# Zeroing a scatter buffer from a strip in HBM, and other places for the routing steps of two attention stages

### What does this kernel compute?

```python
x = x + tanh(g_xattn[0]) * decay_summary(layernorm(x), ctx)
x = x + tanh(g_ffn[0])   * linear(layernorm(x))
x = x + tanh(g_xattn[1]) * masked_attention(layernorm(x), ctx, mask)
x = x + tanh(g_ffn[1])   * mixture_top4_of_16(layernorm(x))          # softmax router
x = x + tanh(g_xattn[2]) * attention_32_heads(layernorm(x), ctx)
x = x + tanh(g_ffn[2])   * mixture_top2_of_16(layernorm(x))          # sigmoid router
x = x + tanh(g_xattn[3]) * channel_attention_8_heads(layernorm(x), ctx)
x = x + tanh(g_ffn[3])   * mixture_top4_of_16(layernorm(x))          # sigmoid, bias, 2 of 4 groups
```

### What does the change do?

Zeros: SyncE stores a strip of 16 x 264 zeros once to HBM, waits for it at the start of the linear stage, and then issues all sixteen stores of zeros there, from HBM to HBM, one run of 16 rows for each of 128 parts. The bias rows' round trip through HBM in the masked attention moves from SyncE's queue to GpSimd's. Many heads: the choice, the count and the placement move to the end of the batch's VectorE and TensorE work, the scatters one batch later, and three ScalarE copies to later steps. Channel heads: the first group is counted and scattered one batch later, its steps are advanced at every second step only, and `bias_scores` gives way twice more.

```diff
-    def write_zeros(eng, first, end):
-        of_block = slots_in.rearrange("(t p) d -> p t d", p=P)
-        for e in range(first, end):
-            eng.dma_start(of_block[:, e * NB:(e + 1) * NB, :], xs_wide[:, 0:1, :].broadcast_to([P, NB, W])
-                          ).then_inc(zeroed, 16)
+    def write_zeros(eng):
+        of_block = slots_in.rearrange("(b p t) d -> b p (t d)", p=P, t=NB)
+        strip = io["zeros"].rearrange("(a n) -> a n", a=1).broadcast_to([P, NB * W])
+        for e in range(NE):
+            eng.dma_start(of_block[e], strip).then_inc(zeroed, 16)
...
# setup, SyncE
-                write_zeros(sp, 0, 2)
+                sp.dma_start(io["zeros"].rearrange("(a n) -> a n", a=NB // 2), flat(xs_wide[0:NB // 2])
+                             ).then_inc(strip_ready, 16)
...
# linear, SyncE
-                write_zeros(sp, 2, 7)
+                sp.wait_ge(strip_ready, 16)
+                write_zeros(sp)
...
# masked attention, SyncE
-                sp.dma_start(bias_raw, io["l2_gub"]).then_inc(b_in, 16)
-                for i in range(3):
-                    sp.wait_ge(b_parted, i + 1)
-                    sp.dma_start(bias_rows[i].rearrange("(p j) -> p j", j=NE * 2), bias_part[i]).then_inc(b_out, 16)
-                sp.wait_ge(b_out, 48)
-                sp.wait_ge(b_parted, 7)
-                sp.dma_start(gbias[0:3], bias_rows).then_inc(b_back, 16)
-                write_zeros(sp, 7, 10)
-                sp.wait_ge(b_back, 16)
...
# masked attention, GpSimd
+                pool.dma_start(bias_raw, io["l2_gub"]).then_inc(b_in, 16)
                 pool.wait_ge(b_in, 16)
...
-                pool.sem_inc(b_parted, 1)
+                for i in range(3):
+                    pool.dma_start(bias_rows[i].rearrange("(p j) -> p j", j=NE * 2), bias_part[i]).then_inc(b_out, 16)
+                pool.wait_ge(b_out, 48)
+                pool.dma_start(gbias[0:3], bias_rows).then_inc(b_back, 16)
                 root(pool, 8)
                 root(pool, 9)
+                pool.wait_ge(b_back, 16)
...
# many heads
-            scatter_in = {count_in + 2: 2, count_in + 3: 4, count_in + 4: 4, count_in + 5: 4}
+            scatter_in = {count_in + 3: 4, count_in + 4: 4, count_in + 5: 4, count_in + 6: 2}
...
                     if there(b - 3):
-                        count_and_route(b)
+                        route_logits(b)
                     if there(b + 3):
                         project(b + 3)
+                    count(b)
...
-                        if n == 0 and there(b - 1):
+                        if n == 2 and there(b - 1):
                             copy_sums(b - 1)
-                        if n == 4 and (there(b + 3) or there(b - 3)):
+                        if n == 6 and (there(b + 3) or there(b - 3)):
                             copy_x(b)
-                        if n == 6 and (there(b + 1) or there(b - 3)):
+                        if n == 7 and (there(b + 1) or there(b - 3)):
                             copy_v(b)
...
-                    route(b)
+                    if b == count_in:
+                        some(choice, None)
...
+                    if b == count_in - 1:
+                        some(choice, 3)
+                    if b > count_in:
+                        some(placement, {1: 2, 2: 3}.get(b - count_in, 1))
+                some(placement, None)
...
# channel heads
-            count_in = (11, 15)
-            scatter_in = {12: 4, 13: 6, 14: 6, 15: 20}
+            count_in = (12, 15)
+            scatter_in = {13: 6, 14: 8, 15: 22}
...
                     nc.vector.tensor_copy(counts, T[:, L + NE:L + NE + 2 * n]).then_inc(cnt_copied, 1)
+                    if g == 0:
+                        yield
...
-                        next(routing[g], None)
+                        if g or (n % 2 == 0) == (b < count_in[0]):
+                            next(routing[g], None)
...
# bias_scores
         step(nc.vector.tensor_scalar(lg[:, sl], lg[:, sl], 1.0, None, ALU.add))
+        yield
         step(nc.vector.reciprocal(lg[:, sl], lg[:, sl]))
+        yield
...
# first mixture, SyncE
-                if layer == 1:
-                    write_zeros(sp, 10, ZEROS)
```

More of the change, by code:

```diff
@@ L188, in _build @@
     zeroed = top.enter_context(nc.semaphore("zeroed"))
+    strip_ready = top.enter_context(nc.semaphore("strip_ready"))
     kv_done, kv_copied = (top.enter_context(nc.semaphore(n)) for n in ("kv_done", "kv_copied"))
     kv_stored = [top.enter_context(nc.semaphore(f"kv_stored{i}")) for i in range(5)]
-    def write_zeros(eng, first, end):
-        of_block = slots_in.rearrange("(t p) d -> p t d", p=P)
-        for e in range(first, end):
-            eng.dma_start(of_block[:, e * NB:(e + 1) * NB, :], xs_wide[:, 0:1, :].broadcast_to([P, NB, W])
-                          ).then_inc(zeroed, 16)
+    def write_zeros(eng):
[3 more added lines that the diff above has]
+            eng.dma_start(of_block[e], strip).then_inc(zeroed, 16)
     MOE = {1: dict(E=20, I=176, parts=2, k=4, E_I=704), 2: dict(E=18, I=128, parts=1, k=2, E_I=256),
@@ L778, in many_heads @@
              lg_ready, v_ready, s_ready, e_ready, pv_done, pvT_ready, turned_back, i_ready, o_ready, added, own,
-             pool_own, tri_ready, sel_ready, cnt_copied, placed, route_own, mask_ready, row_added, var_ready, rstd_ready, mean_ready, l_ready, r_normed, cleared) = (
+             pool_own, tri_ready, sel_ready, cnt_copied, placed, route_own, mask_ready, row_added, var_ready, rstd_ready, mean_ready, l_ready, r_normed, cleared, counted) = (
                 sem(n) for n in ("normed", "turned", "xT", "p", "sq", "sum", "root", "scaled", "qkt", "q", "k", "lg",
@@ L782, in many_heads @@
                                  "cntc", "placed", "rown", "mk", "rowadd",
-                                 "var", "rstd", "mean", "lready", "rnormed", "clr"))
+                                 "var", "rstd", "mean", "lready", "rnormed", "clr", "counted"))
             ready = [sem(f"ready{u}") for u in range(2)]
@@ L987, in turn_x, with count @@
                     last.then_inc(turned, 1)
-                def count_and_route(b):
-                    pe.wait_ge(xT_ready, b + 4)
+                def count(b):
                     if b == count_in:
+                        pe.wait_ge(l_ready, b - 2)
                         chosen = rt["sel"][:, 0:MIDDLE]
@@ L997, in count_and_route, with route_logits @@
                         nc.tensor.matmul(T[:, D + NE + n_counts:D + NE + 2 * n_counts].rearrange(
-                            "p (e t) -> p e t", e=NE), ones[:], chosen.rearrange("p t e -> p e t"), start=True, stop=True)
+                            "p (e t) -> p e t", e=NE), ones[:], chosen.rearrange("p t e -> p e t"), start=True, stop=True
+                            ).then_inc(counted, 1)
+                def route_logits(b):
+                    pe.wait_ge(xT_ready, b + 4)
                     for c in range(C):
@@ L1195, in placing @@
                 def placing():
-                    dve.wait_ge(l_ready, count_in - 2)
+                    dve.wait_ge(counted, 1)
                     nc.vector.tensor_copy(counts, T[:, D + NE:D + NE + 2 * n_counts]).then_inc(cnt_copied, 1)
+                    yield
                     yield from place_tokens(2, dve, route_step, rt, 0, MIDDLE, (cnt_copied, 1),
@@ L1203, in _, with some @@
                 choice, placement = choosing(), placing()
[L1205 to L1209, removed]
+                def some(steps, n):
+                    for _ in itertools.islice(steps, n):
+                        pass
                 def norms(b):
@@ L1220, in _ @@
                     if b == count_in + 1:
-                        route(b)
+                        next(placement)
                     if there(b + 2):
@@ L2775 @@
     io["slots_out"] = nc.dram_tensor("slots_out", [ROUTED * P, D], F32, kind="Internal").ap()
+    io["zeros"] = nc.dram_tensor("zeros", [NB * W], F32, kind="Internal").ap()
     io["kv"] = nc.dram_tensor("kv", [P, NB, 2 * D], F32, kind="Internal").ap()
```

### What does the profiler show before the change?

One profiled execution on the slowest core, in us unless ns is written; L12 is line 12 of the kernel. 1 busy time (PEld: TensorE's weight loads), 2 busy tenths in 40 slices (PEclk: granted clock), 3 DMA queues, 4 the chain that ended last, 5 costly groups with the idle time before them and its releaser, 6 DMA issues. The chain is left out here.

```text
span 1252.4 us, 25495 instructions
## 1 busy us (share of the span) xinstructions
PE 1072.4 (86%) x7158; PEld 785.5 (63%) x7159; DVE 748.3 (60%) x2777; ACT 498.2 (40%) x1341; POOL 605.5 (48%) x945
## 2 busy tenths in 40 slices
PE   4987799999999998699997989948887867799970
PEld 4564688886777775366556778825554536588850
DVE  6765545234444443788764555567777876555548
ACT  0055322213333332477663234415664542244430
POOL 5652105762333334666561525545564675455550
PEclk9988799999999998799998999968997978899995
DMA  9897982222333333421520145440000622456547
GB/s 400 261 335 234 344 272 75 104 100 84 109 106 106 108 105 115 142 103 61 210 73 23 70 117 154 127 156 2 2 2 1 271 96 84 128 163 166 162 127 313
DMA packets 96045, 175.74 MB, mean 140 GB/s; under 512 B 11518, under 2 KB 71166, under 8 KB 94846
## 3 DMA queue, kind: packets, MB, share of 16 engines
q1 hardware_dynamic: 74841, 117.85, 29.9%
q0 software_dynamic: 17664, 48.91, 10.7%
q10 hardware_dynamic: 3456, 7.93, 1.7%
HBM read 85.89 MB, written 88.76 MB: 139 GB/s over the span
## 5 line engine op out<-in xcount | busy, mean ns | idle before, releaser
L2338 PE MATMUL bank<-weights,xT 128*128 x832 | 242.0, 414 | 0.2 <-ACT xT L2434 0.2
L2161 POOL DMA_INDIRECT slots_out<-weights,y_rows x128 | 122.5, 957 | 116.5 <-DVE y_rows L2605 71.1
L2155 POOL DMA_INDIRECT slots_in<-xn_wide,row_in x110 | 106.8, 971 | 123.9 <-ACT rows L2410 59.6
L2338 PEld LDWEIGHTS bank<-weights,xT 128*128 128x128 f32 x832 | 143.1, 192 | 24.7 <-issue 0.7
L2161 POOL DMA_INDIRECT slots_out<-pack,y_rows x80 | 76.5, 956 | 137.2 <-DVE y_rows L2605 133.5
L2434 ACT COPY xT<-bank 128x256 f32<-128x256 f32 x208 | 77.4, 372 | 115.4 <-PE bank L2330 115.1
L2249 PE MATMUL bank<-xT,weights 128*128 128x256 f32 x416 | 106.2, 401 | 2.4 <-ACT xT L2398 2.4
L1570 PE MATMUL bank<-ctx,weights 32*128 32x256 f32 x512 | 79.7, 457 | 30.1 <-DVE weights L1726 24.3
L1643 ACT ACTIVATE weights<-bank 128x512 f32<-128x512 f32 x128 | 72.6, 596 | 60.8 <-PE bank L1578 60.7
L1726 DVE TENSOR_REDUCE weights<-bank 128x2 f32<-128x512 f32 x128 | 85.7, 682 | 15.1 <-PE bank L1570 14.7
L2582 DVE TENSOR_TENSOR weights<-weights,bank 128x128 f32<-128x128 f32 x128 | 36.8, 288 | 95.1 <-ACT weights L2438 95.1
(11 more groups left out here) (436 smaller groups left out, 2456.7 us busy)
## 6 DMA issues: line engine op xcount, KB each, us to landing
slots_in<-xs_wide SPq DMA_DIRECT2D x16, 2112.0 KB, 19.4
weights<-slots_in SPq DMA_DIRECT2D x96, 132.0 KB, 2.3
xs_wide<-slots_in SPq DMA_DIRECT2D x72, 132.0 KB, 2.3
weights<-slots_out SPq DMA_DIRECT2D x17, 512.0 KB, 8.3
rows<-slots_out SPq DMA_DIRECT2D x16, 512.0 KB, 3.3
weights<-in_l_gu SPq DMA_DIRECT2D x1, 7040.0 KB
pack<-slots_in SPq DMA_DIRECT2D x40, 132.0 KB
weights<-in_l_gu SPq DMA_DIRECT2D x1, 4352.0 KB
```

Of the source, the lines that this page charges most:

```text
L2155: pool.indirect_dma_start(out=slots_in, in_=xn_wide[:, t, :], in_offset=None, out_offset=bass.IndirectOffsetOnAxis(ap=row_in[:, t, i:i + 1 ...
L2161: pool.indirect_dma_start(out=slots_out, in_=y[:, n % U, :], in_offset=None, out_offset=bass.IndirectOffsetOnAxis(ap=y_rows[:, n % U:n % U ...
L2338: last = nc.tensor.matmul(out, xT[:, n.c % 2, c, :], flat(gu_w[:, ds(e, 1), c, :]), start=(c == 0), stop=(c == C - 1 and layer != 2))
```

### How fast was the old version?

| | before |
|---|---|
| median of 3 runs | 1253.67 us (1250.26 to 1254.46) |
| profiled execution, its own time | 1254.13 us |
| its span in the profile | 1252.4 us |
| mean granted TensorE clock | 0.923 of full |
| TensorE busy | 1072.4 us (86%) |
| VectorE busy | 748.3 us (60%) |
| GpSimd busy | 605.5 us (48%) |
| ScalarE busy | 498.2 us (40%) |
| store of zeros per expert | 16 of 2112.0 KB, median 19.4 us from issue to landing |

### Faster or slower?

The edit cost 3.0% of the run time.

| | before | after |
|---|---|---|
| median | 1254.07 us (10 runs) | 1292.02 us (10 runs, 1288.36 to 1295.51) |
| span of the profiled execution | 1252.4 us | 1287.7 us |
| mean granted TensorE clock | 0.923 | 0.906 |
| store of zeros, issue to landing, median | 19.4 us | 69.1 us |
| HBM read | 85.89 MB | 120.50 MB |

The ratio is 1.0298, with a 95% interval of 1.0276 to 1.032: the change makes the kernel 38 us slower.

The account below looks back on a forecast made before the run. The prediction saw three limits: SyncE's zero-store issue in the front, TensorE at a granted clock of 0.83 around the many-heads choice, and VectorE's little slack in the channel heads. 1253.7 - 8 - 3 - 5 gave about 1238 us, range 1224 to 1256.

Parts of the forecast that it names:

- I expect a short issue, so the gap goes.: Front, end of linear stage: longer zero-store descriptors shorten SyncE's issue, removing ScalarE's 5.85 us idle and some slow clock; 8 us saved.
- The strongest way to slower, HBM to HBM at half of 340 GB/s, with the scatters waiting for the zeros.: Front: stores end near 280 us, scatters start some 85 us late, perhaps 60 stay, about 1300 us; slower overall had chance 0.13.
- The bias rows' trips on GpSimd's queue.: Masked attention: the bias rows' round trips, ahead of the roots on GpSimd's queue, could cost a few us.
- The many heads, 3 us.: Many-heads stage, around its choice: the choice in small pieces behind the batch's own work gives back 3 us.
- The channel heads, 5 us saved.: Channel heads, first group's choice and placement: at every second step some work falls into VectorE's slack, saving 5 of 14.2 us.

### Why was the prediction wrong?

The forecast was 1238 us, from 8 us gained in the front, 3 in the many heads and 5 in the channel heads. Measured were 1292.02 against 1254.07 us; the front, counted to the first scatter, cost 38.5 us where 8 were to be gained. **The main cause is that all sixteen stores of zeros are issued in one stage: SyncE issued them until 134.26 us, a stage ends only when every engine has left it, and the next one began at 134.93 instead of 103.94.** With the zeros and the bias rows put back, the kernel took 1252.70 us.

*"I expect a short issue, so the gap goes."* This is the step that failed. It had seen rightly that the end of SyncE's issue opened the next stage, with 5.85 us of idle ScalarE before. It took the issue as a cost per piece, to be cut by longer pieces. It is a cost of a full queue: nine issues of the strip went out 0.65 us apart, and the last six took 8.8 us each at the mean, about the time in which a store drains. The kernel before showed this already. The 14.24 us that the prediction read as one issue are two, as the x2 of that row says, of 6.72 and 7.48 us; the issues there took 6.0 to 7.5 us each once several followed one another, and 2,112 KB at 340 GB/s, a store's drain, are 6.4; and it issued five in that stage, not sixteen. The sign of the term turns on that: 16 stores less the nine that can wait make some seven times 8 us from 78 us on, so about 134. Two runs show that the hold comes from the place and not from the source. With all sixteen in that stage but from SBUF the issue lasted until 165.00 and the kernel took 1314.70 us; with the strip kept as source and the issues spread over four stages, five took 3.19 us, the next stage began at 101.28, and the kernel took 1263.88 us.

*The strongest way to slower, HBM to HBM at half of 340 GB/s, with the scatters waiting for the zeros.* The kernel did end slower, but not this way. That its 1300 us lie near the 1292 measured is chance. The rate was 248 to 290 GB/s while nothing else ran, not 170, and in the changed kernel the stores were done by about 207 us, 27 before the first scatter at 233.89. What moved that scatter by 38.5 us was 31.0 of the hold, 1.2 in the masked attention and 6.3 in the first mixture.

*What the prediction did not look at: the other stores.* With the strip spread over four stages the kernel still took 11 us more than with the zeros from SBUF and the bias rows put back (1263.88 and 1252.70 us). ScalarE stores keys and values through the same DMA engines and reuses their space. In the changed kernel those stores took 14.3 and 18.4 us to land at the median between 70 and 215 us, beside 5.9 and 6.1 before, and in the first mixture ScalarE waited 9.33 us for one. With the strip spread over four stages such waits were 9.08 and 7.4 us. The second fell at 150 to 157.5 us, in a stage that starts at a low granted clock anyway: from 140 us on, in stretches of 10 us, it was 0.50, 0.50 and 0.63 of full there, and 0.55, 0.60 and 1.00 in the kernel before, where no such wait stood (0.50 is 1.2 GHz). With all sixteen stores in the linear stage but from SBUF, in pieces of 1,056 bytes, the stores of keys and values made beside them landed in 6.3 us. So the long pieces, their source in HBM or the slower drain, and not the mere presence of zeros, make the others late; which of these, no run separates. The Trainium skill, "DMA: Bandwidth & Descriptors", in "Queues, rings and completion order", says that each DMA engine takes turns between queue rows a packet at a time; the trace agrees in so far as the stores issued on ScalarE's queue at 96.38 and 98.10 us landed 17.7 us later at the median, while stores of zeros were waiting on SyncE's queue until about 207; how long a turn is, no row here shows.

*The bias rows' trips on GpSimd's queue.* They were named as a risk of a few us. In the change they cost little: from its first norm to the start of the next stage the masked attention took 36.98 us (134.93 to 171.91), and 35.75 before. With the strip spread that stage ended at 139.7, as before, although it had begun 2.7 us earlier. GpSimd stood 3.46 us at its end, and 1.24 before, so some 2.2 of the 2.7 are put down to the last trip, an estimate.

*The many heads, 3 us.* Right in kind, too small: 6.3 us between the first and the last add (129.68 to 123.34), 7.4 with the stage's ends. Of this, 3.8 lie in the four batches around the choice, which is what was forecast, and 2.2 in the last three, which was not. The pace beside them stayed at 8.6 us, so the later ScalarE copies made no difference there that can be seen; whether the moved steps or the copies give the 3.8 and the 2.2 was not tried apart.

*The channel heads, 5 us saved.* Wrong sign: 4.5 lost. A part of what was forecast came about. The three batches that took 43.80 us took 36.01, but they held the choice and the placement before and only the choice after; with the fourth batch, where most of the placement now lies, 53.52 us became 50.80, so 2.7 us were saved there and not 5. The forecast missed what follows. The placement, at half pace, ended only after the add of batch 11 (1020.63); GpSimd stood 11.36 us before its first scatter, its six scatters of 1.27 us then ran ahead of the root that the next norm needs, ScalarE waited 5.12 us for the root and VectorE 4.83 for ScalarE. With the placement at every step again, and the choice still at every second, the wait was 2.58 us and the kernel took 1246.72 us, 6.0 less than the 1252.70 with the half pace, both with the zeros and the bias rows as in the kernel before. Even so the whole of this stage gained 1.1 us: the work was moved, and hardly hidden.

### What carries over to other kernels?

An issue of a DMA is cheap only while the queue has room; count how many transfers can wait in it (here nine in 128 pieces each, two in 2,048) and how long one drains, and what the issuing engine holds up meanwhile: here the end of a stage for all engines. Spread large background transfers over the stages, so that no stage issues more than the queue can take, and look at whose small transfers share the DMA engines with them. When steps are spread thinner to hide them, follow the last of them to the engine that waits for it in order: a late result in an in-order queue also delays everything behind it.

### What did the runs show of the hardware?

- SyncE's queue took nine stores of 2,112 KB (128 pieces of 16.9 KB) before an issue had to wait, and the issues then took 8.8 us each at the mean. With the stores in 2,048 pieces of 1,056 bytes the third issue already waited, and from it to the sixteenth they took 6.4 us each (74.84 to 165.00).
- HBM to HBM drained at 248 to 290 GB/s with the DMA engines full, SBUF to HBM at 340 in shorter pieces. No run stored long pieces from SBUF, so the source and the size of the pieces are not told apart.
- Stores of 256 KB on another queue landed in 14.3 and 18.4 us (medians) beside the strip's stores and in 5.9 to 6.4 us beside those from SBUF, with the DMA engines full in both. With the strip spread, and the DMA engines busy for 0.77 to 0.89 of the time, they still took 14.3 and 21.0. Once the stores of zeros were over, they took 2.0.
- With TensorE idle from 97 to 136 us the granted clock was 0.59 from 98 to 108 and 0.50 in the next 30 us; it was 0.86 from 138 to 148, when TensorE was busy again.
